# Two of eight attention batches moved behind the experts' blocks, with roots, logits and first weight parts on other engines

**Trace summary.** One profiled execution on the slowest core, in us unless ns is written; L12 is line 12 of the kernel. 1 busy time (PEld: TensorE's weight loads), 2 busy tenths in 40 slices (PEclk: granted clock), 3 DMA queues, 4 the chain that ended last, 5 costly groups with the idle time before them and its releaser, 6 DMA issues.

```text
span 328.0 us, 6487 instructions
## 1 busy us (share of the span) xinstructions
PE 285.0 (87%) x1736; PEld 247.4 (75%) x1737; DVE 151.7 (46%) x361; ACT 137.4 (42%) x324; POOL 206.5 (63%) x165
## 2 busy tenths in 40 slices
PE   6797969997998699999999999999999999997000
PEld 6464858896986589889988988988988998886000
DVE  2777964784664223333333243243333333322892
ACT  3765224645555223343334334334324334333830
POOL 2970057777147992697699995933934915777851
PEclk9999977997998989999999999999999999999655
DMA  7999012323206871144154181261262113544561
GB/s 208 355 384 347 1 66 96 112 98 113 66 0 212 271 228 52 56 163 140 48 178 126 49 252 53 69 231 64 71 217 64 48 48 111 159 119 142 159 191 67
DMA packets 29167, 44.58 MB, mean 136 GB/s; under 512 B 3297, under 2 KB 24673, under 8 KB 28130
## 3 DMA queue, kind: packets, MB, share of 16 engines
q1 hardware_dynamic: 24066, 25.02, 23.0%
q0 software_dynamic: 5088, 19.40, 19.0%
HBM read 27.89 MB, written 16.52 MB: 135 GB/s over the span
## 4 chain that ended last, share of the span: by engine, by line
PE 74%; DVE 13%; DMA 4%; ACT 4%; issue 3%; SPq 0%; DVEq 0%; ACTq 0%
PE bank L799 33%; PE bank L819 17%; PE bank L730 8%; PE bank L808 5%; PE bank L761 3%; DMA work_j<-rows 3%; PE bank L770 3%; PE bank L743 2%; DVE xn L1120 2%; DVE xn L1126 2%; PE bank L749 1%; DMA xs<-in_x 1%; DVE bns L888 1%; PE bank L667 1%; ACT xn L622 1%
## 5 line engine op out<-in xcount | busy, mean ns | idle before, releaser
L799 PE MATMUL bank<-gu_h,parts_j 128*128 x312 | 103.6, 414 | 0.6 <-POOLq L406 0.6
L799 PEld LDWEIGHTS bank<-gu_h,parts_j 128*128 128x128 f32 x312 | 57.2, 193 | 12.0 <-issue 1.0
L799 PE MATMUL bank<-gu_l,parts_j 128*128 x156 | 62.6, 401 | 0.0
L1100 DVE TENSOR_TENSOR parts_j<-bank,parts_j 128x512 fp32r<-128x512 f32 x39 | 27.0, 692 | 69.0 <-ACT parts_j L594 69.0
L819 PE MATMUL bank<-dn_h,parts_j 128*128 x312 | 56.5, 279 | 1.6 <-DVE parts_j L1100 1.6
L819 PEld LDWEIGHTS bank<-dn_h,parts_j 128*128 128x128 f32 x312 | 50.2, 188 | 5.4 <-issue 1.8
L1095 DVE TENSOR_TENSOR work_j<-bank,work_j 128x512 f32<-128x512 f32 x39 | 27.0, 691 | 56.3 <-PE bank L799 56.3
L599 ACT ACTIVATE work_j<-bank 128x256 f32<-128x256 f32 x39 | 15.0, 384 | 87.0 <-PE bank L819 87.0
L361 POOL DMA_INDIRECT rows<-xn,slots_i x32 | 30.9, 966 | 30.2 <-DVE slots_i L1049 20.8
L372 POOL TENSOR_TENSOR gu_h<-st_gu,ones 128x2048 fp32r<-128x2048 f32 x7 | 25.2, 3595 | 38.2 <-PE bank L819 36.7
L382 POOL TENSOR_TENSOR gu_l<-st_gu,gu_h 128x2048 fp32r<-128x2048 f32 x8 | 36.8, 4601 | 12.0 <-ACT dn_h L550 11.5
(11 more groups left out here) (147 smaller groups left out, 466.0 us busy)
## 6 DMA issues: line engine op xcount, KB each, us to landing
st_gu<-in_w_gu POOLq DMA_DIRECT2D x7, 1024.0 KB, 5.2
rows<-parts_j SPq DMA_DIRECT2D x1, 4992.0 KB, 21.0
work_j<-rows SPq DMA_DIRECT2D x39, 128.0 KB, 2.1
rows<-work_j SPq DMA_DIRECT2D x39, 128.0 KB, 1.7
work_j<-in_w_dn POOLq DMA_DIRECT2D x7, 512.0 KB, 4.3
work_a<-in_x SPq DMA_DIRECT2D x1, 2048.0 KB, 9.8
result<-xn SPq DMA_DIRECT2D x7, 256.0 KB, 2.5
xs<-in_x SPq DMA_DIRECT2D x3, 512.0 KB, 6.2
```

The costliest lines, as they stand in the source:

```text
L799: ins = pe.matmul(bank[2 * up + u][:, :], a[:, u, k, :], c, start=(n == 0), stop=(n == 3 * KD - 1))
L1100: dve.tensor_tensor(dT_l[:, u, :, :], bank[4][:, :], dT_h[:, u, :, :].bitcast(F32), ALU.subtract).then_inc(s_dT, 1)
```

**Timings so far.**

| what | before |
|---|---|
| median of 3 runs | 328.42 us |
| the profiled execution's own time | 329.84 us |
| span of its profile | 328.0 us |
| PE (TensorE matmul) busy | 285.0 us (87%) |
| DVE (VectorE) busy | 151.7 us (46%) |
| ACT (ScalarE) busy | 137.4 us (42%) |
| POOL (GpSimd) busy | 206.5 us (63%) |
| PE busy from 0 to 46 us | 36.31 us |
| PE busy from 112 to 290 us | 176.63 us (11.63, 35.00 and 130.00) |
| PE busy from 303 us to the end | 0.00 us |
| DVE busy from 303 us to the end | 17.13 us |

**Computes.**

```python
    def _L0_attn_ref(X, ln_w, ln_b, W_in, b_in, W_out, b_out):
...
        h = _layernorm(X, ln_w, ln_b)
        qkv = h @ W_in + b_in
        Q, K, V = jnp.split(qkv, 3, axis=-1)
        Q = _rope_half(Q)
        K = _rope_half(K)
        A = jnp.sum(_cos_sim(K) * V, axis=-2)
        Y = A[:, None, :] * Q
        Y = Y @ W_out + b_out
        return Y + X

    def _L0_ffn_ref(hidden_states, gate_weight, gate_up_proj, down_proj):
...
        router_logits = x @ gate_weight.T
        probs = jax.nn.softmax(router_logits.astype(jnp.float32), axis=-1)
        top_v, top_i = jax.lax.top_k(probs, top_k)
        top_v = top_v / top_v.sum(axis=-1, keepdims=True)
...
        def expert_step(acc, inp):
            gu, dp, w = inp
            gate, up = jnp.split(x @ gu.T, 2, axis=-1)
            hidden = jax.nn.silu(gate) * up
            y = hidden @ dp.T
            return (acc + w[:, None] * y, None)
...
    x = L0_attn_X
    xn = _layernorm(x, axis=-1)
    s = _L0_attn_ref(xn, L0_attn_ln_w, L0_attn_ln_b, L0_attn_W_in, L0_attn_b_in, L0_attn_W_out, L0_attn_b_out)
    g = _silu(_L0_ffn_ref(xn, L0_ffn_gate_weight, L0_ffn_gate_up_proj, L0_ffn_down_proj))
    x = x + s * g
    return x
```

**Change tried.** Only six batches (EARLY) are computed ahead of the jobs. The input projection of batch 6 starts ahead of the last job's down projection, and batches 6 and 7 follow it, interleaved on VectorE and ScalarE with the weighing of the experts' results. The late batches' gathered results lie in the staging buffer of the weights, and their sums in `xn`; the second copy of `x` is needed for the early tiles alone and is loaded behind the last job's store. The square roots and reciprocals of the layer norms become powers of -0.5 on GpSimd, on [128 x 2] and [128 x 4] elements. The logits' matmuls write tokens in rows directly, so their copies and transposes are gone. The low parts of expert 0's weights are subtracted on VectorE between the early batches instead of on GpSimd. The combine weights come from one exponential per token instead of eight. Small inputs are loaded from ScalarE's queue. The diff, cut to its core:

```diff
+EARLY = 6
+EARLY_TILES = EARLY * TPB
+
+POOL_TILES = 10
+
 POOL_PAIR = 6
 
+FIRST_GU = 4
...
+            sp.wait_ge(s_first_lo, FIRST_GU)
+            sp.dma_start(st_gu[:, :, :], w_gu[:, 1, :, :]).then_inc(s_stgu1, 16)
+            sp.wait_ge(s_first_lo, FIRST_PARTS)
+            sp.dma_start(st_dn, w_dn[:, 1, :, :]).then_inc(s_stdn1, 16)
+
             sp.wait_ge(s_scat, 16 * TOPK * NT)
-            for j in range(2):
-                load(j, j % 2)
-
-            sp.wait_ge(s_qTp, B)
-            sp.dma_start(x_again, xch).then_inc(s_xa, 16)
-            for j in range(2, 4):
+            for j in range(4):
                 load(j, j % 2)
             with sp.Fori(1, (JOBS - 3) // 2) as i:
...
+            sp.dma_start(x_first, xch[:, 0:AGAIN, :]).then_inc(s_xa, 16)
+            sp.dma_start(x_rest[:, 0:EARLY_TILES - AGAIN, :], xch[:, AGAIN:EARLY_TILES, :]).then_inc(s_xa, 16)
...
+            def factors(n):
+
+                g = slice(GROUPS[n].start, GROUPS[n].stop)
+                pool.wait_ge(s_mv, n + 1)
+                link(pool.tensor_scalar(var2[:, g], mv[:, g, 1], 1.0 + EPS, EPS * EPS, ALU.mult, ALU.add))
+                many = g.stop - g.start
+                link(pool.tensor_tensor(rst[:, 0, g], var2[:, g], halves[:, 0:1].broadcast_to([P, many]), ALU.pow))
+                link(pool.tensor_tensor(nb0[:, g], mv[:, g, 0], rst[:, 0, g], ALU.mult))
+                pool.tensor_scalar(nb[:, g], nb0[:, g], -1.0, 1.0, ALU.mult, ALU.add).then_inc(s_nb, 1)
+                link(pool.tensor_scalar(var1[:, g], mv[:, g, 1], EPS, None, ALU.add))
+                link(pool.tensor_tensor(rst[:, 1, g], var1[:, g], halves[:, 0:1].broadcast_to([P, many]), ALU.pow))
+
+            def normalise(t):
+
+                pool.tensor_scalar(xn[:, t, :], xs[:, t, :], mv[:, t, 0:1], rst[:, 1, t:t + 1],
+                                   ALU.subtract, ALU.mult).then_inc(s_xn, 1)
+
+            factors(0)
+            factors(1)
+            normalise(0)
+            normalise(1)
...
+            pool.wait_ge(s_first_lo, FIRST_PARTS)
+            pool.sem_inc(s_ready, 1)
             pool.wait_ge(s_jobs, 1)
-            for e in range(E):
+            for e in range(1, E):
...
             for u in range(TPB):
                 copy_right(0, 0, u)
             norms(0, 0)
-            for b in range(B):
-                if b + 1 < B:
+            for b in range(EARLY):
+                if b + 1 < EARLY:
                     copy_right(b + 1, (b + 1) % 2, 0)
                 mix(b)
-                if b + 1 < B:
+                if b + 1 < EARLY:
                     copy_right(b + 1, (b + 1) % 2, 1)
                     norms(b + 1, (b + 1) % 2)
-                if b == B - 2:
-
-
-                    turned(0, 0, bank[1])
-                    act.activation(unused[:, :], ones[:, 0:1], ACT.Silu)
-                if b < len(GROUPS[-1]):
-                    normalise_rows(GROUPS[-1].start + b)
-                if b < FIRST_PARTS:
-                    first_expert(b)
-                if b < B - 2:
+                for n in range(2 * b, min(2 * b + 2, FIRST_PARTS)):
+                    first_expert(n)
+                if b < EARLY - 1:
                     evict(b)
-            evict(B - 2)
+
+            act.activation(unused[:, :], ones[:, 0:1], ACT.Silu)
+            evict(EARLY - 1)
+            act.wait_ge(s_zfill, 16)
+            turned(0, 0, bank[1])
...
+            act.activation(unused[:, :], ones[:, 0:1], ACT.Sqrt)
             act.wait_ge(s_wts, 1)
             act.wait_ge(s_biased, NT)
-            for t in range(4):
-                weigh_first(t)
+            to_weigh = iter(range(NT))
+            for u in range(TPB):
+                copy_right(EARLY, EARLY % 2, u)
+            norms(EARLY, EARLY % 2)
+            for b in range(EARLY, B):
+                if b + 1 < B:
+                    copy_right(b + 1, (b + 1) % 2, 0)
+                    weigh_first(next(to_weigh))
+                    weigh_first(next(to_weigh))
+                mix(b)
+                if b + 1 < B:
+                    weigh_first(next(to_weigh))
+                    weigh_first(next(to_weigh))
+                    copy_right(b + 1, (b + 1) % 2, 1)
+                    norms(b + 1, (b + 1) % 2)
+                    weigh_first(next(to_weigh))
+                    weigh_first(next(to_weigh))
+            act.activation(unused[:, :], ones[:, 0:1], ACT.Silu)
             for k in range(NT // 2):
-                for t in range(2 * k + 4, min(2 * k + 6, NT)):
-                    weigh_first(t)
+                for t in (next(to_weigh, None), next(to_weigh, None)):
+                    if t is not None:
+                        weigh_first(t)
                 gates(k)
...
+            def logits(b):
+                pe.wait_ge(s_hTl, b + 1)
+                for u in range(TPB):
+                    t = TPB * b + u
+                    n = 0
+                    for k in range(KD):
+                        for a, c in ((hT_h, wg_h), (hT_l, wg_h), (hT_h, wg_l)):
+                            ins = pe.matmul(bank[7][:, t * E:(t + 1) * E], a[:, b, u, k, :], c[:, k, :],
+                                            start=(n == 0), stop=(n == 3 * KD - 1))
+                            n += 1
                 ins.then_inc(s_logit, 1)
-
-            def logit_rows(q):
-                pe.wait_ge(s_lT, q + 1)
-                for t in range(4 * q, 4 * q + 4):
-                    ins = pe.transpose(bank[7][:, t * E:(t + 1) * E], lT[:, q, (t % 4) * P:(t % 4 + 1) * P],
-                                       ident[0:E, 0:E])
-                ins.then_inc(s_rows, 1)
...
+            keep_warm(bank[5][:, 0:P], 10)
+            project(1, 0)
             pe.wait_ge(s_ol, 1)
-            for b in range(B - 1):
-                project(b + 1, 0)
+            keep_warm(bank[5][:, 0:P], 8)
+            for b in range(EARLY):
+                if 0 < b < EARLY - 1:
+                    project(b + 1, 0)
                 mix(b, b % 2)
-                project(b + 1, 1)
+                if b < EARLY - 1:
+                    project(b + 1, 1)
+                else:
+                    keep_warm(bank[0][:, 0:P], 6)
                 project_out(b)
 
 
-
-            pe.wait_ge(s_right, TPB * B)
+            pe.wait_ge(s_right, TPB * EARLY)
             turn(0, 0, 0, bank[1])
-            mix(B - 1, (B - 1) % 2)
             pe.wait_ge(s_jobs, 1)
             this, nxt = expert(0), expert(1)
             carried = [pe.alloc_register(f"expert{n}") for n in range(2)]
             for r, v in zip(carried, (this, nxt)):
                 pe.reg_mov(r, v)
-            pe.wait_ge(s_rope, TPB * B)
+            pe.wait_ge(s_rope, TPB * EARLY)
             at = ready(this)
             half(0, 0, at, 0)
             half(0, 0, at, 1)
-            project_out(B - 1)
             turn(1, 1, 0, bank[5])
...
+                last = j == JOBS - 1
+                this, nxt = nxt, job_step(j, j % 2, this, nxt, turned=None if j + 2 >= JOBS else j // 2 + 1,
+                                          between=(lambda: project(EARLY, 0)) if last else None)
+
+            project(EARLY, 1)
+            for b in range(EARLY, B):
+                if b + 1 < B:
+                    project(b + 1, 0)
+                mix(b, b % 2)
+                if b + 1 < B:
+                    project(b + 1, 1)
+                project_out(b)
...
+            def first_low(n):
+
+                dve.wait_ge(s_first, n + 1)
+                if n < FIRST_GU:
+                    here = (n // 2, slice((n % 2) * I, (n % 2 + 1) * I))
+                    o, a, h = (v[:, here[0], here[1]] for v in (gu_l[:, 0, :, :], st_gu, gu_h[:, 0, :, :]))
+                else:
+                    here = slice(2 * (n - FIRST_GU), 2 * (n - FIRST_GU) + 2)
+                    o, a, h = dn_l[:, 0, here, :], st_dn[:, here, :], dn_h[:, 0, here, :]
+                dve.tensor_tensor(o, a, h.bitcast(F32), ALU.subtract).then_inc(s_first_lo, 1)
...
+            parts = iter(range(FIRST_PARTS))
+            for b in range(EARLY):
+                if b + 1 < EARLY:
                     rotate(b + 1, (b + 1) % 2, 0)
                 low_mixed(b)
-                if b + 1 < B:
+                if b + 1 < EARLY:
                     rotate(b + 1, (b + 1) % 2, 1)
                     weigh(b + 1, (b + 1) % 2)
-                if b == 1:
+                if b == 0:
                     jobs()
-                if b == 2:
+                elif b == 4:
                     weights()
-                if b == B - 2:
-                    turned(0, 0, bank[1])
+                else:
+                    for n in (next(parts, None), next(parts, None)):
+                        if n is not None:
+                            first_low(n)
+            turned(0, 0, bank[1])
...
+            def late_sum(b):
+
+                dve.wait_ge(s_att, b + 1)
+                dve.wait_ge(s_biased, NT)
+                two = ss(TPB * b, TPB)
```

(110 more changed lines are left out.)

271 lines of the change are left out of this document (122 added, 149 removed).

**After the run.** Change in run time: +5.9%.

The changed kernel takes 349.25 us (median of 4 runs, 346.38 to 349.58) against 329.23 us of the kernel before (four runs here). The ratio is 1.0594 with a 95% interval of 1.0517 to 1.0671: 5.9% slower. Ratios leave out executions that are more than 1.5% above the fastest of their kernel; where that spread matters, the times of all executions are given. The profiled execution took 348.92 us, its span is 346.6 us.

What follows compares the result with a forecast made beforehand. The prediction took TensorE to bound the attention, with VectorE working almost without a break in the tail. It summed 328.4 - 19.5 + 13.5 = 322.4 us and predicted 322.5 us, range 316 to 331 us.

Steps and rivals of the forecast that it cites:

- The head: Start of the kernel: no logit copies, no late load and x issued earlier were estimated to save 2.5 us.
- The hand-over: From batch 5's mixing to job 1: 5 us plus 5 us, so job 1 starts at about 98 us, 15.5 us earlier.
- The tail: Behind the last job's down projection: two late attention batches and two added sums on VectorE were to cost 13.5 us more.
- its two pieces of 18 us each: In the tail: 18 us from last down projection to batch 7's low part, another 18 us for remaining weighing and finishing.
- The jobs: The experts' work between hand-over and tail: claimed to stay, apart from about 1.5 us less for projections no longer starting cold.
- The first, cold projection: Job 1's gate and up projections: no longer starting cold, to save about 1.5 us (4.54 us against 2.79 us later).
- 19.5 us less: Ahead of the jobs: the total saving forecast from the earlier job 1, projections not starting cold, and the head.
- The named rival: Unfilled late chains grow the tail 19 us, slowed early batches leave 15 us gain: 332.4 us; no chance of its own.
- its two large terms: The forecast's saving of 19.5 us ahead of the jobs and its added 13.5 us in the tail.

**Why the prediction was wrong.**

The prediction was 322.5 us, 2% faster; the kernel took 349.25 us, 5.9% slower. The main cause is in the head: it has the logits in tokens-in-rows form, 96 matmuls that write 8 columns each, TensorE's granted clock stood at 0.5 (1.2 GHz) from 17 to 53 us, and the first projection started 15.2 us later, which is more than the two attention batches that left the stretch (7.05 us each). Put into the kernel before, alone, this form brought the clock down to 0.5 with no gap on TensorE, delayed the first projection by 10.8 us (in the execution of 341.4 us, the longest) and the kernel by 2.2% (336.0 to 339.1 us in the three others). With the old form and its warming matmuls put back into the changed kernel, two executions took 338.5 and 339.0 us, a ratio of 1.027 instead of 1.059; two others took 348.4 and 350.7 us, of which the traced one had lost its gain again at the hand-over. Why this form brings the clock down no run shows.

Point by point:

- The head was put at 2.5 us less. It became 15.2 us more, 17.6 us at the mixing of batch 0, since batch 0's projections ran mostly at half clock too (6.8 us instead of 4.3). This is the step that failed, and by far the most. It counted the copies and transposes that go and the earlier loads of `x`, and gave the new matmuls no price. Even at full clock three of them take 0.33 us, so 96 take about 10.6 us (an estimate, 32 times 0.33), against about 1.4 us for each of the four old groups of six, 5.6 us in all, and 1.6 us for the transposes that went; at half clock three take 0.64 us, which makes about 20.5 us for 96 by the same estimate. Nor did the 2.5 us come when the old logits, the powers first, the earlier combine weights and the later wait for `x` were put together: there the first projection still started 3.5 us later than before (36.59 against 33.06), and batch 0's mixing 5.9 us later.
- GpSimd's powers were not priced either. One takes 0.69 to 0.73 us on two columns and 1.03 us on four, and two normalised tiles (2.44 us) stand ahead of the third group's. With the powers first, the projections started 5.4 us earlier at the same half clock.
- Between the head and the hand-over a gain came that had no term. The prediction took 7.05 us for every batch, from rows that show some of them; in the kernel before, two of the five steps from batch 0's mixing to batch 5's took 9.86 and 10.71 us, and after the change none takes over 7.08. So the five take 34.4 us instead of 41.8, and of the 17.6 us that the head had lost 10.2 are left at batch 5's mixing. In the 10.71 us TensorE had waited 2.01 us for VectorE's low part behind the combine weights in their old form. With the new logits put into the kernel before, alone, the long steps stayed (10.06 and 10.71 us); which other part of the change removed them stays open.
- The hand-over was forecast right in its mechanism. The wait for the rows behind the second copy of `x`, in which TensorE had stood 3.03 us ahead of job 1, is gone, and the projections of job 1 take 2.83 us instead of 4.54. From the mixing of batch 5 to job 1 it had been 25.5 us; about 10 were predicted, 15.5 measured, and 11.4 with those four parts of the change undone or moved. 4.1 us of the difference are a VectorE operation of 0.17 us that took 4.30 us while GpSimd split expert 1's weights. With the combine weights one batch earlier, where GpSimd only scatters, this stall was gone and none of four executions took 348 us or more, as two of four had with the old logits alone.
- The tail was put at 13.5 us more; it is 20.4 us more (25.2 to 45.6). The term was mis-sized by one overlooked wait: VectorE waits 5.71 us for the second copy of `x` ahead of batch 7's rotation. With the wait moved to the first step that reads `x`, the tail was 39.7 us, 14.5 more than before, and the kernel took 340 to 343 us instead of 346 to 350 in three of four executions. Apart from that wait the term came out right, two batches in the tail costing about what they cost ahead of the jobs, but in part by luck: its two pieces of 18 us each don't give 13.5. From the end of the last down projection to VectorE's last operation it was 19.8 us before (302.81 to 322.57), and 36 would be 16.2 more. With the wait moved, the pieces were 15.1 us (300.86 to 315.94) and 19.4 us (315.94 to 335.38).
- The jobs stayed as they were. From job 1 to the end of the last down projection it is 187.0 us against 189.1. The first, cold projection accounts for 1.7 us of it. Another 1.60 us was a wait of TensorE in the last job; batch 6's first projection, about 2.2 us (297.23 to 299.42), now stands there. Ahead of the end of the last down projection 19.5 us less had been forecast in all, and 1.8 came.
- The named rival, slow early batches and a tail of 19 us more, at 332.4 us, was no better: the early batches keep their 7 us each (71.06 to 78.14 us from one mixing to the next) with the low parts on VectorE between them, and it too left the head as it was.

With the old logits, GpSimd's powers first, the combine weights one batch earlier and the later wait for `x`, all four together, the kernel takes 327.96 us, a ratio of 0.994 (0.990 to 0.998). So these four together account for the loss. What is left of the change, the moved batches together with the powers on GpSimd, the low parts on VectorE, the shorter combine weights and the queues, is faster by 0.2 to 1.0% where 2% had been forecast: its two large terms (16.5 us less ahead, 14.6 more behind) nearly cancel, and 6.2 of the 16.5 us are the shorter steps between the early batches, which had no term. The move of the batches by itself was not run. How much each is worth is known only roughly, since they overlap and the first number rests on the two shorter of four executions: from the ratios 3.2% for the logits' form (1.0594 to 1.0273) and 2.3% for the wait for `x` (1.0594 to 1.0365). The remainder, about 1.0% (1.0594 - 0.9941 is 6.5%), is left for GpSimd's order and the stall together. With GpSimd's order changed alone the kernel took 338.2 to 354.1 us, too wide a spread for a share; its trace has the 5.4 us.

The Trainium skill describes the clock in "TensorE: Matmul & The Clock Gate", section "What's actually happening": the clock is released by activity and throttled by default, by a monitor of how busy the array has been. In this trace the array's records are busy all the time and the clock still falls, so here the busy row of the profile alone did not tell that the clock would hold. In the changed kernel the fall came in a 2.00 us gap; that the clock falls without this gap too is shown by the kernel with the powers first. The stall at the hand-over is what the Trainium skill states in "SBUF — State Buffer", section "SBUF: two separate sides": VectorE, with two inputs in SBUF, and GpSimd, reading SBUF, contend for a shared port pair that whoever starts first holds for the whole instruction, and the other blocks. The trace with the old logits agrees: GpSimd's operation ran from 93.26 to 97.77 us, and VectorE's, started at 93.55, ended at 97.80. In the changed kernel the ends agree too (103.93 and 103.97 us), but VectorE's record starts 0.64 us ahead of GpSimd's there, so it doesn't show who came first.

**What to carry to other kernels.**

Price a matmul by its count and form, not by its output: turning the operands of a small product so that it writes 8 columns made 96 matmuls out of 24 and cost the clock. Look at the granted clock's line beside the busy line: the same three matmuls were "busy" for 0.33 us at full clock and for 0.64 us at half. When work moves across a stage, follow the waits that move with it in the same engine's program order: a wait belongs just ahead of the first instruction that needs it, and short VectorE operations on SBUF belong where GpSimd has no long ones. Read the time of a step from all of its repeats: two of five steps took 9.86 and 10.71 us, not 7.05.

**What the runs showed of the hardware.**

- The granted clock fell to 0.50 while TensorE was busy without a break, in two kernels: at 16 us, behind 4.00 busy us of 4.00, and at about 18.5 us, behind 6.00 busy us of 6.00 from 12 to 18 us. The first had run 128x8 matmuls since 14.75 us; the second had run them, apart from one turning, from 13.02 to 16.5 us, and then matmuls of 128 to 512 columns up to the fall. In the first it came back behind 128x128 matmuls at about 33 us and fell again, still without a gap, at about 37 us behind 24 more of the 128x8 ones. In the changed kernel it came back only at 53 us, 5 us into the dense 128x512 and 128x256 projections.
- The length of a gap alone did not tell whether the clock falls. With the old logits in the changed kernel a gap of 2.73 us left it at 1.00, and one of 3.05 us was followed by about 3 us at half clock; in the kernel before, a gap of 2.01 us that ended at 76.06 us and one of 2.69 us that ended at 45.33 us were followed by half clock too.
- VectorE's two-input operations on 128x16 floats in SBUF took 4.30, 4.25, 2.41 and 2.32 us instead of 0.17 to 0.21 while GpSimd worked on 128x2048 or 128x1024 floats, and which of them were caught changed from kernel to kernel. One with a single tensor input (an addition of a constant) was caught as well: 1.29 us with the old logits and 3.81 us with the powers first, where it took 0.15 us in the changed kernel. With the old logits put back, batch 5 was mixed 6.3 us earlier (92.12 instead of 98.44 us) and the jobs still started only 0.8 us earlier (108.67 instead of 109.42).
- A power on GpSimd took 0.69 to 0.73 us for 128x2 elements and 1.03 us for 128x4, where its multiplications and additions of that size took 0.2 us.
